# Seven half-depth products for eight: pairs of experts in a 2x2x2 scheme

## The diff under test

Experts 0 and 1 are done as before. The other 126 go in 63 pairs. The node tiles 0 and 2 are paired with tiles 1 and 3; with the depth cut in two halves (B11, B21 of the even expert, B12, B22 of the odd one) a 2x2x2 scheme of seven half-depth products stands for eight. It needs four differences of weight blocks for each pair (T1 to T4, GpSimd, 128x1024 each) and four sums of `x` blocks, made once. Tile 4 is multiplied plainly, in four half-depth passes. A pair's weights are seven units, each split by ScalarE and VectorE in buffers of its own, and 17 products are folded into `h`, tiles 1 and 3 also with attention weights that are the sum of two or the negative of one. The first expert's products are copied straight to `h`. At the end the tiles are taken in the order 0, 2, 4, 1, 3, the first two transposed before the last unit of the last pair.

```diff
+    UNITS = ("B11", "B21", "T1", "T2", "B22", "T3", "T4")
+    PRODUCTS = [("Q", 4, "odd"), ("Xa", 0, "even"), ("Xb", 2, "even"),
+                ("Ra", 0, "even"), ("Rb", 2, "even"), ("Q", 4, "even"),
+                ("Ya", 1, "odd"), ("Yb", 3, "odd"),
+                ("Xa", 0, "odd"), ("Xb", 2, "odd"),
+                ("Ya", 0, "odd"), ("Yb", 2, "odd"), ("W", 4, "odd"),
+                ("Xa", 1, "both"), ("Xb", 3, "both"),
+                ("Ra", 1, "minus"), ("Rb", 3, "minus")]
+    UNIT_PRODUCTS = [(0, 1, 2), (3, 4, 5), (6, 7), (8, 9), (10, 11, 12), (13, 14), (15, 16)]
...
         @program.sync
+            with sp.Fori(1, PAIRS) as p:
+                sp.wait_ge(unit_split, p * 7 + (UNITS.index("B11") + 1 - 7))
+                sp.wait_ge(t_ready, p * 4 + (1 - 4))
+                load_block("B11", p * 2 + PLAIN)
+                sp.wait_ge(t_ready, p * 4 + (3 - 4))
+                load_block("B12", p * 2 + (PLAIN + 1))
+                sp.wait_ge(unit_split, p * 7 + (UNITS.index("B21") + 1 - 7))
+                sp.wait_ge(t_ready, p * 4)
+                load_block("B21", p * 2 + PLAIN)
+                sp.wait_ge(unit_split, p * 7 + (UNITS.index("B22") + 1 - 7))
+                load_block("B22", p * 2 + (PLAIN + 1))
...
         @program.gpsimd
+            pool.wait_ge(x2_f_ready, 4)
+            even, odd = x2_f[:, :, 0:4:2, 0:TP], x2_f[:, :, 1:4:2, 0:TP]
+            first_k, last_k = slice(0, HALF), slice(HALF, K)
+            link(pool.tensor_tensor(s_f[:, 0, :, :, 0:TP], odd[:, first_k], odd[:, last_k], ALU.add))
+            link(pool.tensor_tensor(s_f[:, 1, :, :, 0:TP], s_f[:, 0, :, :, 0:TP], even[:, first_k], ALU.subtract))
+            link(pool.tensor_tensor(s_f[:, 2, :, :, 0:TP], even[:, first_k], odd[:, first_k], ALU.subtract))
+            pool.tensor_tensor(s_f[:, 3, :, :, 0:TP], even[:, last_k], s_f[:, 1, :, :, 0:TP], ALU.subtract)\
+                .then_inc(s_ready, 1)
...
+            with pool.Fori(1, PAIRS) as p:
+                pool.wait_ge(block_loaded["B11"], p * 16 + 16)
+                pool.wait_ge(block_loaded["B12"], p * 16 + 16)
+                pool.wait_ge(unit_split, p * 7)
+                t_sum("T1", "B12", "B11")
+                pool.wait_ge(block_loaded["B22"], p * 16 + 16)
+                pool.wait_ge(t_ready, p * 4 + 1)
+                pool.wait_ge(unit_split, p * 7 + 1)
+                t_sum("T2", "B22", "T1")
+                pool.wait_ge(unit_split, p * 7 + 2)
+                t_sum("T3", "B22", "B12")
+                pool.wait_ge(block_loaded["B21"], p * 16 + 16)
+                pool.wait_ge(t_ready, p * 4 + 2)
+                pool.wait_ge(unit_split, p * 7 + 3)
+                t_sum("T4", "T2", "B21")
...
         @program.scalar
+            with act.Fori(1, PAIRS) as p:
+                for u in range(7):
+                    name = UNITS[u]
+                    if name in BLOCKS:
+                        act.wait_ge(block_loaded[name], p * 16 + 16)
+                    else:
+                        act.wait_ge(t_ready, p * 4 + t_index(u))
+                    act.wait_ge(product_full, p * NP + (products_through(u) - NP))
+                    unit_hi_of(u)
...
         @program.vector
+            def unit_lo_of(u, before):
+                dve.wait_ge(unit_hi, before + (u + 1))
+                minus_hi(unit_w[u][1], operand[UNITS[u]], unit_w[u][0]).then_inc(unit_split, 1)
...
+            s_lo()
+            unit_lo_of(0, 0)
+            unit_lo_of(1, 0)
             dve.wait_ge(exps_ready, T)
...
+            def take_products(u, p, before, first):
+                for n in UNIT_PRODUCTS[u]:
+                    name, t, kind = PRODUCTS[n]
+                    dve.wait_ge(product_full, before + (n + 1))
...
+                    dve.scalar_tensor_tensor(out=h[:, t, :], in0=bank_at(PAIR_BANK[name])[0:TP, :],
+                                             scalar=weight(p, kind, t), in1=h[:, t, :],
+                                             op0=ALU.mult, op1=ALU.add).then_inc(product_free, 1)
...
+            with dve.Fori(1, PAIRS - 1) as p:
+                take_products(0, p, p * NP, False)
+                unit_lo_of(6, p * 7)
+                for u in range(1, 7):
+                    take_products(u, p, p * NP, False)
+                    unit_lo_of(u - 1, p * 7 + 7)
...
         @program.tensor
+            def pass_of(name, lhs, u, start, done):
+                b = bank_at(PAIR_BANK[name])[0:TP, :]
+                for k in range(HALF):
+                    left = [lhs(part, k) for part in range(2)]
+                    right = [unit_w[u][part][:, k, :] for part in range(2)]
+                    ins = three_pass(b, left, right, start and k == 0, k == HALF - 1, skip_group_check=True)
+                if done:
+                    ins.then_inc(product_full, 1)
...
+                unit(0)
+                product(0, x_block(4, 0), 0, True)
+                product(1, x_block(0, 0), 0, True)
+                product(2, x_block(2, 0), 0, True)
+                unit(1)
+                product(3, x_block(0, 1), 1, True)
+                product(4, x_block(2, 1), 1, True)
+                product(5, x_block(4, 1), 1, False)
+                unit(2)
...
+                pass_of("W", x_block(4, 0), 2, True, False)
+                product(6, s_block(0, 0), 2, True)
+                product(7, s_block(0, 1), 2, True)
+                unit(3)
+                product(8, s_block(1, 0), 3, False)
+                product(9, s_block(1, 1), 3, False)
+                unit(4)
+                product(10, s_block(3, 0), 4, False)
+                product(11, s_block(3, 1), 4, False)
+                product(12, x_block(4, 1), 4, False)
+                unit(5)
+                product(13, s_block(2, 0), 5, False)
+                product(14, s_block(2, 1), 5, False)
+                if last:
+                    tail_transposes(0)
+                    tail_transposes(1)
+                unit(6)
+                product(15, x_block(1, 1), 6, True)
+                product(16, x_block(3, 1), 6, True)
```

More of the change, by code:

```diff
@@ L41, in gps_kernel @@
     EXPERTS = value_w.shape[0]
-    U = 4
+    PLAIN = 2
+    PAIRS = (EXPERTS - PLAIN) // 2
+    HALF = K // 2
     LN_EPS = 1e-5
@@ L72, in gps_kernel, with products_through, previous_product, previous_of_tile @@
         stage_src[stage_l(l)] = stage_l_t.rearrange(kp, k=K)
+    BLOCKS = ("B11", "B21", "B12", "B22")
+    UNITS = ("B11", "B21", "T1", "T2", "B22", "T3", "T4")
+    SUMS_B = ("T1", "T2", "T3", "T4")
+    PRODUCTS = [("Q", 4, "odd"), ("Xa", 0, "even"), ("Xb", 2, "even"),
[5 more added lines that the diff above has]
+                ("Ra", 1, "minus"), ("Rb", 3, "minus")]
+    NP = len(PRODUCTS)
+    UNIT_PRODUCTS = [(0, 1, 2), (3, 4, 5), (6, 7), (8, 9), (10, 11, 12), (13, 14), (15, 16)]
+    PAIR_BANK = {"Xa": 6, "Xb": 7, "Ra": 0, "Rb": 1, "Q": 5, "Ya": 3, "Yb": 4, "W": 2}
+    def products_through(u):
+        return UNIT_PRODUCTS[u][-1] + 1
+    def previous_product(p):
+        return max((q for q in range(p) if PRODUCTS[q][0] == PRODUCTS[p][0]), default=None)
+    def previous_of_tile(p):
+        return max((q for q in range(p) if PRODUCTS[q][1] == PRODUCTS[p][1]), default=None)
+    def last_product(bank):
+        return max(q for q in range(NP) if PRODUCTS[q][0] == bank)
+    def last_of_tile(t):
+        return max(q for q in range(NP) if PRODUCTS[q][1] == t)
     def raw_slot(s):
-        return s % 2 if s < PRE else (s - PRE) % U
+        return s % 2 if s < stage_out else 0
     def raw_loads(s):
-        if s < PRE:
-            return s // 2 + 1
-        return (PRE // 2 if raw_slot(s) < 2 else 0) + (s - PRE) // U + 1
+        return s // 2 + 1
     BANKS = 8
@@ L198, in gps_kernel @@
         attn_t = sb("attn", [TP, T, EXPERTS])
+        attn_both, attn_minus = (
+            iota[0:TP, n * 2 * EXPERTS:(n + 1) * 2 * EXPERTS].bitcast(F32).rearrange("p (a n) -> p a n", a=2)
+            for n in range(2))
         h = sb("h", [TP, T, D])
@@ L202, in gps_kernel @@
         k_exp = xm_t[:, 0:J * TT].rearrange("p (j n) -> p j n", j=J)
-        R = [[sb(f"r{n}_{part}", [128, T * BW], F32R) for part in ("hi", "lo")] for n in range(3)]
+        R = [[sb(f"r{n}_{part}", [128, T * BW], F32R) for part in ("hi", "lo")] for n in range(2)]
         def cols(n):
@@ L214, in gps_kernel @@
         kn_r, q_c, h_r = rows(1), cols(1), rows(1)
-        v_r, o_c, h_c = rows(2), cols(0), cols(2)
+        o_c = cols(0)
         acc_c = cols(1)
@@ L257, in gps_kernel @@
         adj = [sb(f"adj_{part}", [TP, T, TT], F32R, graph) for part in ("hi", "lo")]
+        R.append([sb(f"r2_{part}", [128, T * BW], F32R, graph) for part in ("hi", "lo")])
         graph.close()
[L259 to L264, removed]
+        unit_more = [[sb(f"unit{n}_{part}", [128, HALF, D], F32R) for part in ("hi", "lo")] for n in (4, 5, 6)]
+        t_all = sb("t_all", [128, 4, HALF * D])
+        v_r, h_c = rows(2), cols(2)
```

(181 more changed lines are left out.)

72 lines of the change are left out of this document (40 added, 32 removed).

## The computation

```python
diff = x[:, :, None, :] - positions[None, None, :, :]
distances = jnp.linalg.norm(diff, axis=-1)
attn = jax.nn.softmax(scales / (distances + 0.1), axis=-1)
out = jnp.einsum('btn,btd,nde->bte', attn, x, value_weight)   # n = 128, d = e = 512
return out @ out_W.T + out_b
```

## Baseline

| what | value |
|---|---|
| median of 3 runs | 2151.37 us (2150.53 to 2153.82) |
| span of the profiled execution | 2148.1 us |
| PE (TensorE matmul) busy | 2094.6 us, 98% |
| DVE (VectorE) busy | 1012.3 us, 47% |
| ACT (ScalarE) busy | 359.4 us, 17% |
| POOL (GpSimd) busy | 124.2 us, 6% |
| chain that ended last | PE 95%; DVE 3%; DMA 1%; ACT 1% |
| granted clock of TensorE, 800 to 2000 us | 1.00 of full |
| DMA, mean busy share, 800 to 2000 us | 0.21 |

### Profiler output for the unedited kernel

The page is one execution under the profiler, slowest core; times in us unless marked ns, Lnnn a source line. Parts: engine busy times, 40 slices in busy tenths (PEclk is TensorE's granted clock), DMA queues, the critical chain, the costliest instruction groups (busy, mean ns, idle before and its releaser), DMA issues.

```text
span 2148.1 us, 25397 instructions
## 1 busy us (share of the span) xinstructions
PE 2094.6 (98%) x9595; PEld 1699.3 (79%) x9595; DVE 1012.3 (47%) x1369; ACT 359.4 (17%) x367; POOL 124.2 (6%) x73
## 2 busy tenths in 40 slices
PE   4999998999999999999999999999999999999998
PEld 4888887777777777777777777777777777778777
DVE  7954667444444444444444444444444444444444
ACT  2233224111111111111111111111111111111111
POOL 2025442000000000000000000000000000000000
PEclk9999998999999999999999999999999999999999
DMA  4002221222221222222122222212222221122210
GB/s 135 21 32 72 74 79 40 79 79 78 78 71 67 77 78 78 78 78 74 65 76 78 78 78 78 76 64 76 78 78 78 78 78 63 74 78 78 78 39 24
DMA packets 26371, 153.50 MB, mean 71 GB/s; under 512 B 3365, under 2 KB 3490, under 8 KB 9066
## 3 DMA queue, kind: packets, MB, share of 16 engines
q1 hardware_dynamic: 26346, 153.16, 20.3%
HBM read 151.87 MB, written 1.28 MB: 71 GB/s over the span
## 4 chain that ended last, share of the span: by engine, by line
PE 95%; DVE 3%; DMA 1%; ACT 1%; issue 0%; DVEq 0%; SPq 0%; ACTq 0%
PE psum L1174 30%; PE psum L1173 30%; PE psum L1175 30%; PE psum L1376 3%; PE psum L1234 2%; DMA h<-x 1%; PE psum L1195 1%; DVE work L804 1%; DVE r_lo L782 0%; DVE bn L809 0%; DVE h L819 0%; DVE attn L1105 0%; DVE attn L1104 0%; DVE h L1068 0%; ACT xm L632 0%
## 5 line engine op out<-in xcount | busy, mean ns | idle before, releaser
L1174 PE MATMUL psum<-w_hi,r_lo 128*125 128x512 f32 x2760 | 1091.6, 395 | 0.0
L1173 PE MATMUL psum<-w_hi,r_hi 128*125 128x512 f32 x2760 | 1087.8, 394 | 1.4 <-DVE r_lo L782 0.9
L1175 PE MATMUL psum<-w_lo,r_hi 128*125 128x512 f32 x2760 | 1088.5, 394 | 0.0
L1127 DVE SCALAR_TENSOR_TENSOR h<-psum,attn,h 125x512 f32<-125x512 f32 x635 | 475.9, 750 | 864.2 <-PE psum L1175 864.2
L1173 PEld LDWEIGHTS psum<-w_hi,r_hi 128*125 128x125 f32 x2760 | 513.8, 186 | 132.2 <-DVE r_lo L782 1.1
L1175 PEld LDWEIGHTS psum<-w_lo,r_hi 128*125 128x125 f32 x2760 | 511.8, 185 | 127.2
L1174 PEld LDWEIGHTS psum<-w_hi,r_lo 128*125 128x125 f32 x2760 | 512.0, 186 | 127.0
L763 ACT ACTIVATE w_hi<-raw 128x2048 fp32r<-128x2048 f32 x124 | 237.7, 1917 | 1480.0 <-PE psum L1175 1480.0
L782 DVE TENSOR_TENSOR w_lo<-raw,w_hi 128x2048 fp32r<-128x2048 f32 x126 | 288.8, 2292 | 136.7 <-ACT w_hi L763 134.1
L1234 PE MATMUL psum<-work 125*125 125x128 bf16 x525 | 49.1, 247 | 20.8 <-DVE work L804 20.8
L497 POOL TENSOR_TENSOR w_lo<-raw,w_hi 128x2048 fp32r<-128x2048 f32 x13 | 59.7, 4596 | 148.7 <-ACT w_hi L581 148.7
(11 more groups left out here) (168 smaller groups left out, 519.8 us busy)
## 6 DMA issues: line engine op xcount, KB each, us to landing
raw<-L_ffn_value_weight SPq DMA_DIRECT2D x128, 1024.0 KB, 4.8
raw<-L_mix_w_qkv SPq DMA_DIRECT2D x3, 1024.0 KB, 16.2
raw<-L_gnn_Wr_t SPq DMA_DIRECT2D x3, 1024.0 KB, 7.6
raw<-L_gnn_Wl_t SPq DMA_DIRECT2D x3, 1024.0 KB, 5.0
h<-x SPq DMA_DIRECT2D x5, 250.0 KB
xm<-x SPq DMA_DIRECT2D x1, 1250.0 KB
out<-xm SPq DMA_DIRECT2D x5, 250.0 KB
raw<-L_mix_w_out SPq DMA_DIRECT2D x1, 1024.0 KB, 5.1
```

The costliest lines, as they stand in the source:

```text
L1127: dve.scalar_tensor_tensor(out=h[:, t, :], in0=expert_bank(t)[0:TP, :], scalar=attn_t[:, t, bass.ds(expert, 1)], in1=h[:, t, :], op0=ALU.m ...
L1173: pe.matmul(dest, lhs[0], rhs[0], start=start, stop=False, **more)
L1174: pe.matmul(dest, lhs[1], rhs[0], start=False, stop=False, **more)
L1175: return pe.matmul(dest, lhs[0], rhs[1], start=False, stop=stop, **more)
```

## On the chip

The edit saved 7.6% of the run time.

The changed kernel took 1989.73 us, median of four (1986.53 to 1990.91), beside 2152.6 us for the kernel before, measured again with it: ratio 0.924, 95% interval 0.9227 to 0.9254. The forecast was 1981 us within 1970 to 2002. The profiled executions are 1988.0 and 2148.1 us long, 160.1 us apart.

What follows compares the result with a forecast made beforehand. TensorE, busy 98% of the span, was taken to bound the kernel. From 2151 us, 175 came off for the pairs, 5 and 2 were added for path and group boundaries, 2 came off for the tail: 1981 us, range 1970 to 2002.

Steps and rivals of the forecast that it cites:

- What bounds, and the gain of a pair: Paired loop: TensorE sets the pace; 108 matmuls for 120 take 25.04 us for 27.82, 175 us less over 63 pairs.
- the mean step: TensorE in the loop: each matmul was taken to stay at 0.232 us, from 60 matmuls in 13.91 us.
- more group boundaries on TensorE: TensorE: added group boundaries may cost up to 5 us; 2 us entered the sum.
- VectorE's load: Each pair: 17 folds at 0.75 us and seven low parts at about 1.15 us, 20.8 us, fitting under 25.04.
- That GpSimd and VectorE shut each other out, but lose next to nothing by it in the loop: Loop: GpSimd's 2.3 us differences mostly fall between VectorE's low parts, 2.8 us or more away; loss nearly nothing.
- the one I named as the strongest: Loop, way to slower: four differences delay VectorE's low parts in full, 30.0 us a pair, about 2290 us; slower: 0.04.
- The path to the first pair: Before the loop: sums of x, their split and two early low parts lengthen the chain by 3 to 8 us.
- The tail: After the loop: two tiles transposed ahead give back 2 to 3 us; 2 entered the sum.

## Looking back

### Why the prediction was right, and which of its terms were off

**What bounds, and the gain of a pair: right.** I took it that TensorE sets the pace, that 18 half-depth passes for 20 save 12 matmuls a pair, 2.78 us, and that VectorE fits under it. Measured: a pair takes 25.10 us where two experts took 27.82, so 2.72 us, 171 us in 63 pairs. This is the main cause of the 163 us by which the kernel became faster, and it is shown: with the two passes put back, and all the rest of the change left in, a pair took 27.82 us and the kernel 2158.9 us, 1.0023 of the time before. The 0.06 us by which I had a pair too short come from taking the 12 matmuls at the mean step, 0.232 us; they cost 0.227, and 63 x 0.06 is 3.8 us. I had set 2 us aside for more group boundaries on TensorE.

**VectorE's load: right in size.** I reckoned 20.8 us a pair. The trace shows VectorE busy for 336.4 of 400 us, 21.1 in a pair of 25.10; it has some 4 us of slack, and its idle time ends on TensorE.

**That GpSimd and VectorE shut each other out, but lose next to nothing by it in the loop: right in what it costs, too wide in the gaps.** I reckoned that after each difference of GpSimd begins, VectorE's next low part is 2.8 us or more away. For two of the four it came 1.5 and 2.0 us after, while the difference of 2.4 us still ran. Before the change a product of two SBUF operands took 4.30 us beside a GpSimd instruction; after it, with none at work, the same one took 0.82. In the loop, those two low parts of a pair are stretched, to 1.97 and 1.49 us from 1.22, which comes out of the slack. With GpSimd's differences cut to 8 columns the pair stayed at 25.10 us; with each made twice it took 27.21 us and the kernel 2125.8 us. The danger is thus real, but it came by another road than the one I named as the strongest: VectorE was busy for only 24.4 us of that pair, while GpSimd's eight differences, six of them stretched to 3.2 to 3.4 us, and the copy and low part that follow them filled it. At 2.40 us each they would have fitted under 25.10 (an estimate: some 22 us). The Trainium skill, page "SBUF — State Buffer", section "Who interferes with whom", has the rule behind it: VectorE and GpSimd have one pair of ports in common, an exclusive lock that is held for a whole instruction; VectorE needs it for two SBUF inputs or in a two-port mode, not with at most one SBUF input outside such modes. The trace agrees on each side: low parts and sums with two SBUF inputs were stretched, and folds with one operand in PSUM stayed at 0.74 us with GpSimd busy for 89% of the time.

**The path to the first pair: mis-sized.** I gave 3 to 8 us to the longer chain before the first pair, from the lengths of the added instructions, and put 5 into the sum. The path cost 12.3 us: 4.1 by which the pairs begin later (3.2 of them not the change's doing), 4.4 in which TensorE stood idle in the first pair, 1.6 at the lower clock behind that (0.66 of full over 5 us), and 2.2 idle in the second, which were gone when GpSimd's differences were cut to 8 columns. Without the 3.2 the change's own part is 9.1 us. The added instructions themselves were not what cost it. The low parts ahead of the attention weights are 4.6 us long, but the product before them fell from 4.30 to 0.82 us, as said above, which gives 3.5 back.

I had looked for the lock in the loop only. It struck ahead of it, where GpSimd makes the first four differences in a row, with no pause: five scalings of the attention weights on VectorE took 7.32 us for 1.07, and the sum of two weights behind them 2.35 us for 0.29. With GpSimd held until the weights were done the kernel took 1990.5 us, as before that, because the lock fell on the next five scalings (10.59 us for 2.06). With GpSimd held until these were done too, it took 1985.0 us beside 1989.9 us, and the 4.4 us of idle and the lower clock behind it were gone from the trace: 6.0 us of the 12.3. The Trainium skill, in the section cited above, counts scalings from SBUF to SBUF among the instructions that can take both ports. The two runs with GpSimd held agree: such scalings were long beside GpSimd's differences and had their old length without them.

**The tail: mis-sized, small.** Two tiles transposed ahead were to give 2 us and gave 0.9: 22.8 us before, 20.8 after, and 1.1 us of transposes moved in front.

Together the terms miss by 1.8 + 7.3 + 1.1 = 10.2 us on the spans, the forecast's gain of 170 us against 160 (the 1.8 are the 3.8 us of the mean step less the 2 set aside). The time stayed in the range because its upper end lay 21 us above the point.

### What to carry to other kernels

Where one engine is busy for 98% at a steady step, work taken from it pays in full as long as every other engine's work for the same stretch, lock included, stays under the new pace; add it up for each engine, and put one piece back to prove it. Before giving GpSimd work, list VectorE's instructions beside each GpSimd instruction that take two operands from SBUF, or scale from SBUF to SBUF, and do so ahead of the loop as well: filling a pipeline packs GpSimd's instructions end to end, and there most of a row of short VectorE instructions can pay one GpSimd instruction each. Look also at the ring in which GpSimd's own work waits for VectorE's: the lock stretches both. When a wait is added to get them apart, look in the trace at what the lock meets next.

### What the runs showed of the hardware that was not expected

- Short instructions suffer most from the lock. Five scalings of 128 columns, 0.21 us each, took 7.32 us beside the end of one difference and two whole ones of 2.4 us; five of 512 columns, 0.41 us each, took 10.59 us beside four. Three of the former and four of the latter took 2.2 to 2.6 us each, the rest 0.3 to 0.5. VectorE got about one in for each GpSimd instruction, though GpSimd had the next one ready. It also works the other way: with GpSimd's differences doubled in the loop, six of eight took 3.2 to 3.4 us for 2.40, 0.8 to 1.0 us longer, and the first difference ahead of the loop took 4.39 us.
- A stop of 4.4 us cost TensorE 1.6 us more afterwards, nine matmuls in 3.7 us for 2.1; a stop of 2.2 us in the second pair was followed by one step of 0.33 us and then the full step of 0.23, with the granted clock at 1.00 throughout.
- The changed kernel is 3.2 us behind at 303 us, and 2.8 of these arise between 126 and 157 us, where both kernels do the same: the granted clock from 126 to 150 us was 0.93 in the kernel before and 0.79 after. In the six other kernels, all alike up to that point, it was 0.77 to 1.00, so it varies by itself; whether the change shifts the odds stays open. The run with a clock of 1.00 there is the one with GpSimd held longest, which is why its profiled span (1978.5 us) is 9.0 us under that of the changed kernel run beside it (1987.5 us): 3.0 us of these stand already at 303 us and go with this clock, the other 6.0 come later and are the work of holding GpSimd back.
